# Expert weights of a mixture-of-experts stage: broadcast through TensorE or by DMA from SBUF rows

## The chip, the core and the metric

The kernel runs on one core of a Trainium2 chip. Its engines are TensorE (PE in the profile), VectorE (DVE), ScalarE (ACT), GpSimd (POOL) and SyncE (SP, which here only issues transfers), beside 16 DMA engines. The metric is the device time of one execution in microseconds (us), as the median over runs.

## The reference

Two layers act on 1024 tokens (16 sequences of 64) of width 128. Each has a gated cross attention and a gated feed-forward part. Layer 0: attention of 2 heads with layer norms and masks, then a quantised feed-forward with a convolution over tokens. Layer 1: attention of 16 heads, then a mixture of 8 routed experts and one shared. The change is in this last part:

```python
scores = sigmoid(xf @ gate_w.T)                       # 1024 tokens x 8 experts
_, sel = top_k(scores + expert_bias, 2)               # two experts for each token
top_scores = take_along_axis(scores, sel, axis=1)
...
routed = xf[tok_idx] * scores_sorted[:, None]         # x times its weight
for e in range(8):
    h = silu(routed @ w1[e].T) * (routed @ w3[e].T)
    out_r = out_r + where(expert_ids == e, h @ w2[e].T, 0)
shared = silu(xf @ sw1.T) * (xf @ sw3.T) @ sw2.T
out = shared.at[tok_idx].add(out_r * scores_sorted[:, None])
```

The second multiplication by the weight can be made on either factor ahead of w2, as the silu takes only the first.

## The kernel before

Nothing is gathered: every expert is computed for all tokens, and a token's weight is zero for experts that it isn't sent to. Activations stand transposed, with features on the 128 partitions and tokens along the row. The tokens are cut into two halves g of 512, and e runs over 0 (the shared expert) and 1 to 8.

For each half the steps are these. `xT3` transposes the normed x on TensorE. `gate` multiplies it with the router's weights, `gsig` (ScalarE) is a tanh, and `router` (VectorE) makes of it `cw`: 128 tokens on the partitions, 8 weights for each of 4 tiles. It also splits each weight into three bf16 parts, side by side in `cs`. `cwT` transposes `cs` on TensorE, and `cwT_out` (ScalarE) copies the 24 rows to SBUF. For each expert, `cwb` then multiplies the 24 rows by a selecting matrix of ones (`sel`), which puts the sum of the three parts of expert e's row, 512 tokens long, on all 128 partitions of a PSUM bank. `xs` (VectorE, L873 and L874) waits for it and makes two products: `xs` = x times weight and `xs2` = x times weight squared. `G` multiplies w1 with `xs`, `U` multiplies w3 with `xs2`, `silu` (ScalarE, L638) acts on G, `hid` (VectorE, L884) multiplies the two, and `f1` multiplies the result by w2 and adds up over the experts in PSUM. `f1b` is the last expert's second part. `out` (VectorE, L892) adds x, and SP writes the result to DRAM.

G and U are 512 columns wide in float32, and each shows as two matmul records (two passes); an f1 is four products of 128 columns, with eight records. The matmuls of nearly all steps are issued by one helper line, L904, and most transposes by L900; so steps are told apart by their operands: `bank<-v,wc` is a G or U of a routed expert, `bank<-xT,wc` one of the shared expert, `bank<-w,yz` an f1, `bank<-cwT,sel` a cwb. `bank<-w_o,layer` is the output projection y1 of the last attention, `bank<-layer,v` its product pv1 of probabilities and values. `v` holds xs and xs2 here, `yz` the silu and hid buffers.

The order of the steps on each engine is written out in four tables (PE, ACT, DVE, POOL), and PE_BANKS gives the PSUM bank of each TensorE step. An engine takes its steps strictly in its table's order and waits at a step until that step's inputs are there and its buffer is free. xs and xs2 have three buffers, so three experts can be multiplied ahead. SP issues its transfers in the order of its own code, each after its waits. Of those at the start, the context ctxT and its weights wc (L341 among them) fill 96 partitions, as the context is 96 wide; w_q, w_o and the convolution's taps, which follow, fill 128. The taps (L344) are one row of 3 KB in DRAM that is read once for each partition.

Of the kernel before, what the change touches and what calls it, by code (L numbers as in the profile page):

```python
# [6 lines left out]
    kT1.1.0 v1.1.0 v1.3.1 s2b.1 xT1.0 qT1.0.5 qT1.0.0 qT1.0.2 f0.1 qT1.0.6 qT1.0.7 qT1.0.1 qT1.0.4 qT1.0.3 xT1.1 S1.1
    qT1.1.7 qT1.1.2 S1.0 qT1.1.4 qT1.1.3 qT1.1.5 qT1.1.6 S1.2 P1T.2 qT1.1.1 P1T.0 qT1.1.0 S1.3 S1.4 P1T.3 S1.5 P1T.1
    pv1.1 pv1.0 P1T.6 y1.1 P1T.7 y1.0 pv1.3 P1T.4 S1.6 P1T.5 y1.3 P1T.11 pv1.2 P1T.8 S1.7 P1T.9 P1T.10 y1.2 pv1.5
    P1T.12 pv1.4 y1.5 P1T.13 P1T.14 y1.4 xT3.0 P1T.15 pv1.6 gate.0 pv1.7 y1.6 y1.7 cwT.0 U.0.0 cwb.0.1 cwb.0.5 cwb.0.3  # L10
    cwb.0.6 cwb.0.4 G.0.0 U.0.1 G.0.1 G.0.3 U.0.3 xT3.1 cwb.0.2 f1.0.0 G.0.4 gate.1 G.0.2 U.0.4 U.0.6 U.0.2 G.1.0
    G.0.6 f1.0.1 cwT.1 cwb.0.8 f1.0.2 G.0.5 U.0.5 cwb.1.2 f1.0.3 cwb.1.4 cwb.1.1 cwb.0.7 f1.0.4 G.0.8 U.0.8 G.0.7
    U.1.1 U.0.7 G.1.1 f1.0.5 G.1.2 f1.0.6 U.1.4 f1.0.7 U.1.2 f1.0.8 cwb.1.8 cwb.1.6 f1b.0 U.1.0 G.1.4 cwb.1.5 f1.1.0
    cwb.1.3 cwb.1.7 f1.1.1 G.1.5 U.1.5 G.1.3 f1.1.2 U.1.3 G.1.8 U.1.7 f1.1.3 G.1.6 f1.1.4 U.1.6 f1.1.5 G.1.7 f1.1.6
    U.1.8 f1.1.7 f1.1.8 f1b.1
"""
ACT = """
    kT1_out.0.1 kT1_out.0.2 kT1_out.0.5 kT1_out.0.4 kT1_out.0.0 gates kT1_out.0.3 kT1_out.0.7 kT1_out.0.6 kT1_out.1.7
    kT1_out.1.1 v1_out.3.0 lnT_out.0 v1_out.6.1 v1_out.2.1 cnT_out.0 kT1_out.1.6 sq.3 sq.2 sq.0 sq.1 lnT_out.1
    cnT_out.1 v1_out.5.1 kT1_out.1.2 sq.4 sq.5 qkT0_out.2 sq.7 qkT0_out.3 qkT0_out.1 qkT0_out.0 sq.6 v0_out.2  # L20
    qkT0_out.4 exp0.0 qkT0_out.5 exp0.1 qkT0_out.6 qkT0_out.7 v0_out.1 P0T_out.0 kT1_out.1.4 v0_out.0 P0T_out.1 exp0.2
    oT0_out.0.0 oT0_out.0.1 exp0.3 v1_out.0.0 P0T_out.2 v0_out.3 kT1_out.1.5 v1_out.1.1 kT1_out.1.3 v1_out.7.1 ln1.0
    v1_out.7.0 P0T_out.3 v1_out.0.1 v1_out.5.0 oT0_out.1.1 oT0_out.1.0 v1_out.6.0 xqT_out.0 yb.0.1 yb.0.0 ln1.1
    silu0.0.1 silu0.0.3 v1_out.4.0 silu0.0.2 silu0.0.0 v1_out.2.0 xqT_out.1 v1_out.4.1 yb.1.1 silu0.1.2 yb.1.0
    silu0.1.1 silu0.1.0 silu0.1.3 kT1_out.1.0 v1_out.1.0 v1_out.3.1 xT1_out.0 qT1_out.0.5 qT1_out.0.0 qT1_out.0.2
    qT1_out.0.6 qT1_out.0.7 qT1_out.0.1 qT1_out.0.4 qT1_out.0.3 xT1_out.1 qT1_out.1.7 qT1_out.1.2 exp1.2 qT1_out.1.4
    qT1_out.1.3 exp1.0 qT1_out.1.5 qT1_out.1.6 exp1.3 P1T_out.2 exp1.1 qT1_out.1.1 P1T_out.0 qT1_out.1.0 exp1.4 exp1.6
    P1T_out.3 exp1.7 P1T_out.1 oT1_out.1.0 oT1_out.1.1 oT1_out.0.0 P1T_out.6 oT1_out.0.1 exp1.5 P1T_out.7 exp1.11
    exp1.10 oT1_out.3.0 P1T_out.4 oT1_out.3.1 exp1.8 P1T_out.5 exp1.9 P1T_out.11 oT1_out.2.0 oT1_out.2.1 P1T_out.8
    exp1.12 P1T_out.9 P1T_out.10 exp1.13 exp1.14 oT1_out.5.0 oT1_out.5.1 oT1_out.4.0 P1T_out.12 exp1.15 oT1_out.4.1  # L30
    P1T_out.13 P1T_out.14 xT3_out.0 P1T_out.15 oT1_out.6.0 oT1_out.6.1 gsig.0 oT1_out.7.1 oT1_out.7.0 cwT_out.0
    silu.0.0 silu.0.1 silu.0.3 xT3_out.1 silu.0.4 gsig.1 silu.0.2 silu.0.6 cwT_out.1 silu.1.0 silu.0.5 silu.0.8
# [6 lines left out]
    conv.1.1 amc.1.2 conv.1.0 x2.0 stats.2.0 amc.1.1 amc.1.0 amc.1.3 am2.1 xnorm.2.0 zq.1 x2.1 stats.2.1 xnorm.2.1
    max1.3 max1.2 sub1.2 sub1.3 max1.0 sub1.0 sum1.2 rcp1.2 max1.1 sum1.0 rcp1.0 sub1.1 max1.5 max1.4 sum1.3 sub1.4  # L40
    sum1.1 rcp1.3 rcp1.1 max1.6 sub1.6 max1.7 sub1.7 sum1.6 sub1.5 rcp1.6 sum1.7 max1.8 rcp1.7 max1.11 max1.9 max1.10
    sum1.4 sum1.5 sub1.11 rcp1.4 sub1.10 x3.1 x3.0 rcp1.5 sum1.11 rcp1.11 sum1.10 sub1.8 max1.13 sub1.9 sum1.8 rcp1.8
    sum1.9 x3.3 rcp1.9 rcp1.10 max1.12 stats3.0 sub1.12 stats3.3 max1.14 sum1.12 sub1.13 rcp1.12 sub1.14 sum1.13 x3.2
    rcp1.13 sum1.14 rcp1.14 stats3.2 max1.15 sub1.15 stats3.1 x3.5 sum1.15 rcp1.15 xnorm.3.0 stats3.5 x3.4 stats3.4
    router.0 x3.6 stats3.6 x3.7 stats3.7 xs.0.1 xs.0.3 xnorm.3.1 hid.0.0 hid.0.1 xs.0.4 xs.0.2 hid.0.3 xs.0.6 router.1
    hid.0.2 xs.0.5 hid.0.4 hid.0.6 hid.0.5 xs.0.8 xs.0.7 xs.1.1 hid.0.8 xs.1.2 xs.1.4 hid.0.7 hid.1.1 hid.1.2 out.0.0
    out.0.1 hid.1.0 xs.1.5 hid.1.4 xs.1.3 xs.1.7 xs.1.8 hid.1.5 hid.1.3 xs.1.6 hid.1.6 hid.1.7 hid.1.8 out.1.0 out.1.1
# [1124 lines left out]
```

## Time and profile before

| | |
|---|---|
| median of 3 runs | 199.94 us (199.81 to 200.73) |
| profiled execution, its own time | 200.57 us |
| its span, from first to last instruction | 198.8 us |
| TensorE busy | 190.4 us, 96% of the span |
| VectorE busy | 141.6 us, 71% |
| ScalarE busy | 110.5 us, 56% |
| GpSimd busy | 64.0 us, 32% |

The profile is of one execution, whose time lies 0.63 us above the median of the runs. Between its span and its time lie 1.77 us. An engine's busy time is the sum of its records; matmuls overlap in the pipeline and each record is longer than the pitch at which they follow, so TensorE's cost of a step is read from the distance of starts.

### The profile page before, as it was taken

Reading aid. Unit: us, or ns where it says so; the run is one execution under the profiler, and the core shown is the slowest. Engines: PE = TensorE matmul, PEld = TensorE weight load, DVE = VectorE, ACT = ScalarE, POOL = GpSimd, SP = SyncE. Lnnn points to the kernel's source line nnn. Section 1 sums busy time; section 2 is a strip of 40 time slices with the busy share of each in tenths; the row PEclk is TensorE's granted clock in tenths of the full one; section 3 lists DMA queues with packets and bytes.
Section 4 is the critical chain, followed back from the end, with each engine's and each line's share of the span. In section 5 each row is a group of like instructions: output and inputs, shape, how many; then the busy total and the mean of one; then the engine's idle time right before and its main releaser. Section 6 shows DMA issues by size and latency. Waiting matters only on the chain.

```text
span 198.8 us, 5182 instructions
## 1 busy us (share of the span) xinstructions
PE 190.4 (96%) x2112; PEld 126.0 (63%) x2112; DVE 141.6 (71%) x352; ACT 110.5 (56%) x225; POOL 64.0 (32%) x78
## 2 busy tenths in 40 slices
...
DMA packets 3657, 7.20 MB, mean 36 GB/s; under 512 B 369, under 2 KB 1874, under 8 KB 3634
## 3 DMA queue, kind: packets, MB, share of 16 engines
...
q14 instruction: 6, 0.05, 0.1%
...
## 4 chain that ended last, share of the span: by engine, by line
PE 80%; DVE 7%; ACT 6%; POOL 3%; issue 2%; DVEq 0%
PE bank L904 68%; PE bank L900 9%; ACT layer L529 2%; PE bank L909 2%; ACT xn L548 2%; DVE xn L651 1%; POOL rs L432 1%; DVE stats L669 1%; DVE x L748 1%; ACT L577 1%; POOL xb L451 1%; DVE x L798 1%; POOL rs L435 1%; PE bank L1031 0%; DVE conv_ws L716 0%
## 5 line engine op out<-in xcount | busy, mean ns | idle before, releaser
L638 ACT ACTIVATE yz<-bank 128x512 f32<-128x512 f32 x18 | 10.6, 597 | 36.5 <-PE bank L904 36.3
L904 PE MATMUL bank<-v,wc 128*128 128x512 f32 x64 | 30.3, 595 | 0.0
L473 POOL TENSOR_TENSOR layer<-layer,rr 128x512 f32<-128x512 f32 x16 | 16.5, 1045 | 24.4 <-DVE rr L825 24.4
L904 PEld LDWEIGHTS bank<-w,yz 128*128 128x128 f32 x144 | 18.3, 191 | 7.6 <-issue 6.5
L884 DVE TENSOR_TENSOR yz<-yz,bank 128x512 f32<-128x512 f32 x18 | 12.3, 685 | 10.8 <-PE bank L904 7.0
L904 PE MATMUL bank<-w,yz 128*128 128x128 f32 x144 | 19.9, 281 | 0.0
L904 PEld LDWEIGHTS bank<-v,wc 128*128 128x128 f32 x64 | 11.2, 191 | 9.2 <-issue 8.8
L900 PE MATMUL bank<-ident,layer 128*128 128x128 f32 x104 | 15.9, 280 | 0.7 <-POOL layer L468 0.6
L904 PE MATMUL bank<-ctxT,wc 96*128 96x512 f32 x32 | 15.3, 600 | 0.6 <-issue 0.6
L904 PE MATMUL bank<-xT,w_q 128*128 128x512 f32 x32 | 15.1, 603 | 0.7 <-issue 0.7
L904 PE MATMUL bank<-wc,ctxT 96*128 96x512 f32 x32 | 15.6, 596 | 0.0
L904 PE MATMUL bank<-w_o,layer 128*128 128x128 f32 x128 | 15.6, 277 | 0.0
L904 PEld LDWEIGHTS bank<-w_o,layer 128*128 128x128 f32 x128 | 14.8, 192 | 0.1
L900 PEld LDWEIGHTS bank<-ident,layer 128*128 128x128 f32 x104 | 11.3, 141 | 3.2 <-issue 2.1
L873 DVE TENSOR_TENSOR v<-xT,bank 128x512 f32<-128x512 f32 x16 | 10.9, 682 | 3.3 <-PE bank L904 3.3
L591 ACT ACTIVATE yz<-bank 128x512 f32<-128x512 f32 x16 | 9.5, 595 | 6.1 <-PE bank L904 5.9
L503 ACT ACTIVATE kT<-bank 128x512 f32<-128x512 f32 x16 | 9.7, 604 | 5.7 <-PE bank L904 5.7
L804 DVE TENSOR_REDUCE nm<-bank 128x8 f32<-128x512 f32 x16 | 10.5, 675 | 3.3 <-PE bank L904 3.3
L614 ACT ACTIVATE layer<-bank 128x512 f32<-128x512 f32 x16 | 8.9, 595 | 4.8 <-PE bank L904 4.8
L595 ACT ACTIVATE layer<-layer 128x512 f32<-128x512 f32 x16 | 10.1, 630 | 2.4 <-DVE layer L816 2.3
L874 DVE TENSOR_TENSOR v<-v,bank 128x512 f32<-128x512 f32 x16 | 11.0, 687 | 0.6
L816 DVE TENSOR_TENSOR layer<-bank,nm 128x512 f32<-128x512 f32 x16 | 10.8, 680 | 0.8 <-PE bank L900 0.4
...
## 6 DMA issues: line engine op xcount, KB each, us to landing
...
out_dram<-xq SPq DMA_DIRECT2D x4, 128.0 KB, 1.8
...
```

The source lines that it names most:

```text
L473: done(pool.tensor_tensor(e, e, rr1[:, u, :].unsqueeze(2).broadcast_to([P, C1, HD]), ALU.mult), *step)
L503: done(act.activation(kT1[:, g, c, :], ps("kT1", g, c)[:, :], ACT.Copy), *step)
L591: done(act.activation(qT1[:, g, c, :], ps("qT1", g, c)[:, :], ACT.Copy), *step)
L595: done(act.activation(E1[:, u % 4, :], E1[:, u % 4, :], ACT.Exp, scale=HD**-0.5), *step)
L638: done(act.activation(sl[:, i % 3, :], ps("G", g, e)[:, :], ACT.Silu), *step)
L804: done(dve.tensor_reduce(nm1[:, u, :], grouped(ps("S1", u // 2, n=u % 2)[:, :], HD), AX.X, ALU.max, negate=True), *step)
L816: done(dve.tensor_tensor(grouped(E1[:, u % 4, :], HD), grouped(ps("S1", u // 2, n=u % 2)[:, :], HD), nm1[:, u, :].unsqueeze(2).broadcast_t ...
L873: link(dve.tensor_tensor(xs[:, i % 3, :], xT3[:, half_tokens(g)], b[:, :], ALU.mult))
L874: done(dve.tensor_tensor(xs2[:, i % 3, :], xs[:, i % 3, :], b[:, :], ALU.mult), *step)
L884: done(dve.tensor_tensor(hd[:, i % 4, :], sl[:, i % 3, :], ps("U", g, e)[:, :], ALU.mult), *step)
L900: i = pe.transpose(out[0:n_out, n * P:(n + 1) * P], src, ident[:, :])
L904: return pe.matmul(out, lhsT, rhs, start=start, stop=stop, skip_group_check=True)
```

## The change

The split into three bf16 parts, the second identity matrix and the selecting matrix are gone. `cwT` transposes the float32 weights themselves, to 8 rows, and `cwT_out` copies these to SBUF. The 16 `cwb` matmuls are gone too. In their place SP issues 16 transfers, 8 for each half: transfer e reads row e-1 of `cwT` (one partition, 512 float32, 2 KB) once for each partition and writes it to all 128 partitions of `cwb`, which lies where the keys kT1 of the attention were. Each has its own semaphore. `xs` waits for it and makes its two products from SBUF alone. All four order tables and the bank table are new, from the first step on.

```diff
+        cwb = kT1
...
-        cs = sb("cs", [P, T, 24], bf16)
-        cwT = sb("cwT", [24, T * P], bf16)
+        cwT = sb("cwT", [E, T * P])
...
+            for g in range(2):
+                for t in tiles(g):
+                    need(sp, "S1", t)
+                need(sp, "cwT_out", g)
+                for e in range(1, EN):
+                    sp.dma_start(cwb[:, g, e - 1, :], cwT[e - 1:e, half_tokens(g)].unsqueeze(1).broadcast_to([1, P, HN])
+                                 ).then_inc(s[f"in_cw{g}_{e}"], 16)
...
-                    link(dve.scalar_tensor_tensor(cw[:, tt, :], rank[:, tt, :], 2.0, sc[:, tt, :], ALU.is_lt,
-                                                  ALU.mult))
-
-                    link(dve.tensor_copy(cs[:, tt, 0:8], cw[:, tt, :]))
-                    link(dve.tensor_tensor(cres[:, tt, :], cw[:, tt, :], cs[:, tt, 0:8], ALU.subtract))
-                    link(dve.tensor_copy(cs[:, tt, 8:16], cres[:, tt, :]))
-                    done(dve.tensor_tensor(cs[:, tt, 16:24], cres[:, tt, :], cs[:, tt, 8:16], ALU.subtract), *step)
+                    done(dve.scalar_tensor_tensor(cw[:, tt, :], rank[:, tt, :], 2.0, sc[:, tt, :], ALU.is_lt,
+                                                  ALU.mult), *step)
...
-                    dve.wait_ge(*at["cwb", g, e])
...
-                    b = ps("cwb", g, e)
-                    link(dve.tensor_tensor(xs[:, i % 3, :], xT3[:, half_tokens(g)], b[:, :], ALU.mult))
-                    done(dve.tensor_tensor(xs2[:, i % 3, :], xs[:, i % 3, :], b[:, :], ALU.mult), *step)
+                    wait(dve, s[f"in_cw{g}_{e}"], 16)
+                    b = cwb[:, g, e - 1, :]
+                    link(dve.tensor_tensor(xs[:, i % 3, :], xT3[:, half_tokens(g)], b, ALU.mult))
+                    done(dve.tensor_tensor(xs2[:, i % 3, :], xs[:, i % 3, :], b, ALU.mult), *step)
...
-                        i = pe.transpose(out[0:24, m * HD:(m + 1) * HD].bitcast(bf16), cs[:, t, :], identb[:, :])
-                elif name == "cwb":
-
-                    g, e = a
-                    pe.wait_ge(*at["cwT_out", g])
-                    i = mm(out[:, :], sel[:, e - 1, :], cwT[:, half_tokens(g)])
+                        i = pe.transpose(out[0:E, m * P:(m + 1) * P], cw[:, t, :], ident[:, :])
```

On TensorE, the place where the first half's weights are transposed and the experts begin. Before (`bank<-identb,cs` is cwT, `bank<-ident,xn` is xT3 of the second half):

```order
L904 MATMUL bank<-w,xT 128x8 x4
L904 MATMUL bank<-layer,v 64x64 x32
L904 MATMUL bank<-w_o,layer 128x128 x16
L1098 MATMUL bank<-identb,cs 24x128 x4
L904 MATMUL bank<-xT,wc 128x512
L904 MATMUL bank<-cwT,sel 128x512 x5
L904 MATMUL bank<-xT,wc 128x512
L904 MATMUL bank<-v,wc 128x512 x4
L900 MATMUL bank<-ident,xn 128x128 x4
```

The same place of the changed kernel, whose helper lines are L893 and L889 (`bank<-w,xT` is the gate, `bank<-ident,layer` the transposes of probabilities, `bank<-ident,cw` the new cwT):

```order
L893 MATMUL bank<-w,xT 128x8 x4
L889 MATMUL bank<-ident,layer 128x128 x12
L893 MATMUL bank<-layer,v 64x64 x64
L1086 MATMUL bank<-ident,cw 8x128 x4
L893 MATMUL bank<-w_o,layer 128x128 x16
L893 MATMUL bank<-xT,wc 128x512
L893 MATMUL bank<-v,wc 128x512 x2
L893 MATMUL bank<-xT,wc 128x512
L893 MATMUL bank<-v,wc 128x512
L889 MATMUL bank<-ident,xn 128x128 x4
```

The transposes of the weights stand ahead of the last two output projections instead of behind them, twelve transposes and one more pv1 stand between them and the gate, and the five cwb are gone.

On SP, the end of its queue in the changed kernel (w1, w3, the weights' transfers, the results):

```order
L360 DMA wc<-in_w_dram 128x1152
L361 DMA wc<-in_w_dram 128x1152
L368 DMA kT<-cwT 128x1x512 x16
L374 DMA out_dram<-xq 128x2x128 x4
L126 UNCONDITIONAL_BRANCH
```

Before, the four transfers of the result followed the two of w1 and w3 directly; now 16 others stand between them.

## Rows read from the trace of the kernel before

**Rows 1.** Windows: stretch, each engine's busy us, granted clock, DMA share, GB/s.
```profile
0.00:132.49 132.49, 127.09 (x1685) 85.56 (x1685) 97.13 (x260) 93.23 (x195) 62.70 (x76) 1.00 0.15 50
132.49:198.84 66.35, 63.35 (x428) 40.39 (x428) 44.50 (x93) 17.25 (x30) 1.26 (x2) 1.00 0.03 9
```

**Rows 2.** Chain that ended last, in order of time: start, us, what.
```profile
147.57 0.44 PE bank L900 x4
...
157.53 37.88 PE bank L904 x180
...
195.62 0.48 DVE xq L892
```

**Rows 3.** Timeline of PE from 135 us: start, us, what.
```profile
135.59 1.16 PE L904 MATMUL bank<-layer,v 64*64 64x64 f32 x64
...
136.68 3.84 PE L904 MATMUL bank<-w_o,layer 128*128 128x128 f32 x32
...
140.45 0.39 PE L1098 MATMUL bank<-identb,cs 128*24 128x128 bf16 x4
...
141.83 1.25 PE L904 MATMUL bank<-cwT,sel 24*128 24x512 bf16 x5
...
143.01 1.12 PE L904 MATMUL bank<-xT,wc 128*128 128x512 f32 x2
...
179.16 0.60 PE L904 MATMUL bank<-cwT,sel 24*128 24x512 bf16 x2
...
179.69 1.16 PE L904 MATMUL bank<-w,yz 128*128 128x128 f32 x8
...
192.87 1.02 PE L904 MATMUL bank<-v,wc 128*128 128x512 f32 x2
...
193.74 2.10 PE L904 MATMUL bank<-w,yz 128*128 128x128 f32 x16
```

**Rows 4.** Groups by form: busy us, mean ns of one, idle before.
```profile
L873 DVE TENSOR_TENSOR v<-xT,bank 128x512 f32<-128x512 f32 x16 | 10.9, 682 | 3.3 <-PE bank L904 3.3
...
L760 DVE TENSOR_TENSOR xq<-xn,inv_x 128x512 f32<-128x512 f32 x2 | 1.4, 692 | 0.1
...
L904 PE MATMUL bank<-cwT,sel 24*128 24x512 bf16 x16 | 4.8, 379 | 0.0
```

**Rows 5.** Timeline of DVE and ACT around the first router.
```profile
135.94 0.18 DVE L841 TENSOR_SCALAR sc<-ez 128x32 f32<-128x32 f32 x1 [2.32 <-ACT ez L622]
...
138.55 0.19 DVE L852 SCALAR_TENSOR_TENSOR cw<-rank,sc 128x32 f32<-128x32 f32 x1
...
139.44 0.19 DVE L858 TENSOR_TENSOR cs<-cres,cs 128x32 bf16<-128x32 f32 x1
...
140.88 0.59 ACT L626 ACTIVATE cwT<-bank 24x512 bf16<-24x512 bf16 x1 [2.98 <-PE bank L1098]
```

**Rows 6.** Timeline of SP's DMA issues.
```profile
4.20 0.60 SPq L341 DMA_DIRECT2D wc<-in_wc_dram  x1
...
5.89 0.49 SPq L344 DMA_DIRECT2D yz<-in_rows_dram  x1
```

**Rows 7.** DMA issues by line: KB each, median us from issue to landing.
```profile
out_dram<-xq SPq DMA_DIRECT2D x4, 128.0 KB, 1.8
...
wc<-in_wc_dram SPq DMA_DIRECT2D x1, 384.0 KB, 9.2
...
yz<-in_rows_dram SPq DMA_DIRECT2D x1, 384.0 KB, 11.1
```

**Rows 8.** Windows of three stretches with transfers, columns as in group 1.
```profile
11.00:12.50 1.50, 1.50 (x5) 0.48 (x4) 1.50 (x6) 0.98 (x3) 1.40 (x2) 1.00 1.01 247
13.00:15.50 2.50, 2.50 (x11) 1.25 (x10) 1.75 (x6) 1.49 (x4) 2.25 (x4) 1.00 1.01 404
82.25:83.00 0.75, 0.75 (x3) 0.38 (x2) 0.72 (x1) 0.49 (x2) 0.00 (x0) 1.00 1.01 412
```

**Rows 9.** Timeline of PE's first matmuls.
```profile
1.10 3.63 PE L909 MATMUL bank<-idle 128*128 128x256 bf16 x18 [1.10 <-DVE idle L654]
```

More of the change, by code:

```diff
@@ L7 @@
[L7 to L15, printed above, removed]
+    kT1.0.3 kT1.0.2 kT1.0.7 kT1.0.6 kT1.0.1 kT1.0.4 kT1.0.0 kT1.0.5 cnT.0 kT1.1.1 v1.6.0 lnT.0 v1.2.0 cnT.1 qk0.0
+    qk0.1 lnT.1 qk0.2 qk0.3 qk0.6 v0.2 qk0.5 qk0.4 qkT0.0 qkT0.1 qk0.7 v1.3.1 qkT0.3 qkT0.2 v0.3 S0.0 qkT0.4 qkT0.5
@@ new lines @@
+    v0.1 qkT0.6 kT1.1.0 qkT0.7 v1.5.0 wsum v0.0 P0T.0 S0.1 P0T.1 kT1.1.3 pv0.0 v1.5.1 y0.0 P0T.3 v1.0.1 v1.1.0 P0T.2
+    v1.3.0 kT1.1.5 pv0.1 v1.2.1 v1.4.1 kT1.1.6 y0.1 xqT.0 kT1.1.2 h0.0.0 h0.0.1 h0.0.2 h0.0.3 v1.4.0 zT.0.0 zT.0.1
+    xqT.1 zT.0.3 zT.0.2 h0.1.3 s2b.0 h0.1.1 h0.1.0 h0.1.2 zT.1.3 f0.0 zT.1.2 v1.7.0 zT.1.1 zT.1.0 kT1.1.7 v1.1.1
+    v1.6.1 v1.0.0 s2b.1 xT1.0 v1.7.1 qT1.0.2 qT1.0.5 qT1.0.7 f0.1 qT1.0.6 qT1.0.1 qT1.0.4 qT1.0.3 qT1.0.0 kT1.1.4
+    xT1.1 S1.1 qT1.1.4 qT1.1.2 S1.0 S1.3 qT1.1.0 qT1.1.1 qT1.1.5 P1T.2 qT1.1.3 qT1.1.7 P1T.3 S1.2 P1T.0 P1T.1 pv1.1
@@ new lines @@
+    qT1.1.6 pv1.0 S1.4 S1.5 P1T.7 y1.1 P1T.4 S1.7 P1T.6 P1T.5 y1.0 pv1.3 pv1.2 S1.6 P1T.10 P1T.9 y1.2 P1T.8 P1T.11
+    y1.3 pv1.5 pv1.4 P1T.13 y1.5 xT3.0 y1.4 gate.0 P1T.12 P1T.15 P1T.14 pv1.6 pv1.7 cwT.0 y1.6 y1.7 G.0.0 U.0.1 G.0.1
+    U.0.0 G.0.2 xT3.1 U.0.2 f1.0.0 gate.1 G.0.3 f1.0.1 G.0.5 U.0.5 f1.0.2 cwT.1 G.1.0 U.0.3 G.0.8 G.0.4 U.0.4 G.0.6
+    U.1.0 f1.0.3 G.0.7 f1.0.4 U.0.7 U.0.6 f1.0.5 U.0.8 G.1.1 U.1.1 f1.0.6 G.1.2 f1.0.7 f1.1.0 G.1.4 f1.0.8 G.1.3 f1b.0
+    f1.1.1 U.1.2 U.1.3 U.1.4 f1.1.2 G.1.5 U.1.5 f1.1.3 G.1.7 f1.1.4 U.1.7 G.1.6 U.1.6 f1.1.5 G.1.8 f1.1.6 U.1.8 f1.1.7
@@ L16 @@
+    f1.1.8 f1b.1
 """
 ACT = """
[L18 to L32, printed above, removed]
@@ new lines @@
+    exp0.2 v1_out.5.1 P0T_out.3 kT1_out.1.0 v1_out.0.1 v1_out.1.0 P0T_out.2 v1_out.3.0 ln1.0 kT1_out.1.5 oT0_out.1.0
+    v1_out.2.1 oT0_out.1.1 v1_out.4.1 kT1_out.1.6 xqT_out.0 kT1_out.1.2 yb.0.0 yb.0.1 ln1.1 silu0.0.0 silu0.0.1
+    silu0.0.3 v1_out.4.0 silu0.0.2 xqT_out.1 silu0.1.3 yb.1.1 yb.1.0 silu0.1.2 silu0.1.1 silu0.1.0 v1_out.7.0
+    kT1_out.1.7 v1_out.1.1 v1_out.6.1 v1_out.0.0 xT1_out.0 v1_out.7.1 qT1_out.0.2 qT1_out.0.5 qT1_out.0.7 qT1_out.0.6
+    qT1_out.0.1 qT1_out.0.4 qT1_out.0.3 qT1_out.0.0 kT1_out.1.4 xT1_out.1 qT1_out.1.4 exp1.2 qT1_out.1.2 exp1.3 exp1.0
@@ new lines @@
+    qT1_out.1.0 qT1_out.1.1 qT1_out.1.5 P1T_out.2 exp1.1 qT1_out.1.3 qT1_out.1.7 P1T_out.3 exp1.7 P1T_out.0 P1T_out.1
+    exp1.6 oT1_out.1.0 oT1_out.1.1 qT1_out.1.6 exp1.5 exp1.4 oT1_out.0.1 oT1_out.0.0 P1T_out.7 exp1.11 P1T_out.4
+    exp1.8 P1T_out.6 P1T_out.5 exp1.10 exp1.9 oT1_out.3.0 oT1_out.3.1 oT1_out.2.1 oT1_out.2.0 P1T_out.10 P1T_out.9
+    exp1.14 exp1.13 P1T_out.8 P1T_out.11 exp1.15 exp1.12 oT1_out.5.1 oT1_out.5.0 oT1_out.4.0 oT1_out.4.1 P1T_out.13
+    xT3_out.0 gsig.0 P1T_out.12 P1T_out.15 P1T_out.14 oT1_out.6.0 oT1_out.6.1 oT1_out.7.0 cwT_out.0 oT1_out.7.1
@@ L34 @@
+    silu.0.0 silu.0.1 silu.0.2 xT3_out.1 gsig.1 silu.0.3 silu.0.5 cwT_out.1 silu.0.8 silu.0.4 silu.0.6 silu.0.7
+    silu.1.0 silu.1.1 silu.1.2 silu.1.4 silu.1.3 silu.1.5 silu.1.7 silu.1.6 silu.1.8
 """
 DVE = """
-    stats.0.0 gq stats.0.1 mask xnorm.0.0 wabs cnorm.0 xnorm.0.1 cnorm.1 ssr.3 ssr.2 ssr.0 ssr.1 nqk.2 nqk.3 ssr.4
-    ssr.5 nqk.1 nqk.0 ssr.7 nqk.4 ssr.6 nqk.5 max0.0 max0.1 nqk.6 rcp0.0 nqk.7 rcp0.1 wquant max0.2 max0.3 rcp0.2 x1.0
-    stats.1.0 rcp0.3 quant.0 x1.1 stats.1.1 conv.0.1 conv.0.0 quant.1 amc.0.3 amc.0.1 amc.0.2 amc.0.0 am2.0 zq.0
@@ L39 @@
[L39 to L47, printed above, removed]
+    stats.0.0 stats.0.1 cnorm.0 xnorm.0.0 cnorm.1 xnorm.0.1 mask ssr.0 ssr.1 gq wabs ssr.2 ssr.3 ssr.6 nqk.0 nqk.1
@@ new lines @@
+    ssr.5 ssr.4 nqk.3 nqk.2 ssr.7 nqk.4 nqk.5 max0.0 nqk.6 max0.1 nqk.7 rcp0.0 rcp0.1 wquant max0.3 max0.2 rcp0.3
+    rcp0.2 x1.0 stats.1.0 quant.0 x1.1 stats.1.1 conv.0.0 conv.0.1 quant.1 amc.0.0 amc.0.1 amc.0.3 amc.0.2 am2.0 zq.0
+    conv.1.1 conv.1.0 amc.1.3 x2.0 amc.1.2 stats.2.0 amc.1.0 amc.1.1 am2.1 xnorm.2.0 zq.1 x2.1 stats.2.1 xnorm.2.1
+    max1.2 sub1.2 max1.3 sub1.3 max1.0 sum1.2 sub1.0 rcp1.2 max1.1 sum1.3 max1.7 rcp1.3 sub1.1 sum1.0 rcp1.0 sum1.1
+    rcp1.1 sub1.7 max1.6 max1.5 sub1.6 max1.4 sum1.7 sum1.6 rcp1.7 sub1.5 rcp1.6 sub1.4 sum1.5 sum1.4 rcp1.5 rcp1.4
@@ new lines @@
+    max1.9 max1.11 max1.10 sub1.11 max1.8 x3.1 sub1.8 sum1.11 max1.15 sub1.10 sub1.9 stats3.1 sum1.10 x3.0 sum1.9
+    rcp1.10 stats3.0 rcp1.9 rcp1.11 sum1.8 rcp1.8 max1.14 max1.13 sub1.14 sub1.13 max1.12 sum1.14 sum1.13 rcp1.14 x3.2
+    sub1.15 sub1.12 stats3.2 rcp1.13 x3.3 stats3.3 sum1.12 rcp1.12 sum1.15 rcp1.15 xnorm.3.0 x3.5 stats3.5 x3.4
+    stats3.4 router.0 x3.6 stats3.6 xs.0.1 x3.7 stats3.7 xs.0.2 xnorm.3.1 hid.0.1 hid.0.0 xs.0.3 hid.0.2 xs.0.5
+    router.1 hid.0.5 xs.0.8 xs.0.4 hid.0.3 xs.0.6 hid.0.4 xs.0.7 hid.0.7 xs.1.1 hid.0.6 hid.0.8 xs.1.2 hid.1.0 hid.1.1
@@ L48 @@
+    xs.1.4 xs.1.3 out.0.0 out.0.1 hid.1.2 xs.1.5 hid.1.4 hid.1.3 xs.1.7 xs.1.8 xs.1.6 hid.1.5 hid.1.7 hid.1.6 hid.1.8
+    out.1.0 out.1.1
 """
 POOL = """
-    consts0 consts2 rstd.0.0 biases rstd.0.1 consts1 xb.0.1 xb.0.0 rq.1 rq.0 rq.2 rq.3 norm0.0 norm0.1 wtap norm0.2
-    rstd.1.0 norm0.3 rstd.1.1 tap.0.1 tap.0.0 tap.1.1 tap.1.0 xb.1.0 rstd.2.0 xb.1.1 rstd.2.1 norm1.2 norm1.0 norm1.3
-    norm1.1 norm1.6 norm1.7 norm1.4 norm1.5 norm1.11 norm1.8 norm1.9 norm1.10 norm1.12 norm1.13 norm1.14 rstd.3.0
@@ L97 @@
            "qT1": "qT1_out", "S1": "sub1", "P1T": "P1T_out", "pv1": "oT1_out", "y1": "x3", "xT3": "xT3_out",
-           "gate": "gsig", "cwT": "cwT_out", "cwb": "xs", "G": "silu", "U": "hid", "f1": "out"}
+           "gate": "gsig", "cwT": "cwT_out", "G": "silu", "U": "hid", "f1": "out"}
 def results(step):
@@ L159, in build_program @@
         ident = sb("ident", [P, P])
-        identb = sb("identb", [P, P], bf16)
         onesf = sb("onesf", [P, P])
```

38 lines of the change are left out of this document (13 added, 25 removed), and 9 rows, old and new, of the table PE_BANKS.

## The prediction, on record before the result was known

> **What bounds the kernel now.** I read the stages first [rows 1]. From 132.49 us on, where x of the first half is transposed for the experts, TensorE is busy 63.35 of 66.35 us, and the 3.0 us that are missing lie behind its last matmul. VectorE is busy 44.50 us, ScalarE 17.25, the DMA engines 3%. The chain [rows 2] says the same: it stays on TensorE to 195.41 us, its last piece alone 37.88 us, and only then passes to VectorE's `out` at 195.62 and the last transfer. So this stage costs what TensorE does in it, and 16 of its matmuls are the broadcasts that the change takes out. Ahead of the stage TensorE lacks 132.49 - 127.09 = 5.4 us.
>
> **What is removed.** The 16 `cwb` stand in eight stretches. The first holds five and takes from 141.83 to 143.01, the last holds two and takes from 179.16 to 179.69 [rows 3]; all eight come to 4.25 us of distance between starts. That is less than the 4.8 us of busy time in the group [rows 4], since records overlap. The transposes of the weights become float32: four of the bf16 kind take 0.32 us, the distance between the start at 140.45 and the next step, four float32 ones 0.44 [rows 2], so two halves give back 0.24 us. TensorE's net saving is 4.0 us. VectorE loses four small instructions per router: it now ends with the one at 138.55 instead of that at 139.44, 0.9 us sooner, 2.8 us after its start at 135.94 [rows 5]. That is beside the path wherever TensorE is full.
>
> **What VectorE's products cost.** The first product took 682 ns with the weights in PSUM; the nearest instruction with both inputs in SBUF takes 692 [rows 4]. 32 of them cost 0.3 us more in all, on an engine with over 20 us to spare. There is no gain here, and no loss.
>
> **When the first transfer can start.** In the new order y1.6 and y1.7 stand behind `cwT`. They took 140.45 - 136.68 = 3.77 us [rows 3], so TensorE gets to cwT at about 136.7. Between gate and cwT stand three groups of transposes (3 x 0.44) and two pv1 (1.09 each by the row at 135.59), 3.5 us; gsig and the shortened router need 0.35 + 2.8 = 3.15, and are ready in time. Before, the copy to SBUF ended at 141.47, 1.02 us after cwT began [rows 5]; with 0.12 for the longer transposes and up to 0.3 behind another copy on ScalarE, SP issues at about 138.1. A write of 128 KB lands 1.8 us after its issue [rows 7], of which its data take 0.3 at the full rate, so 1.5 is fixed.
>
> **What a transfer costs.** This is the term that decides, and no row shows a transfer whose source is one SBUF partition. Each moves 128 x 2 KB = 262,144 bytes. The bound from below is the full rate of the 16 DMA engines, 404 to 412 GB/s [rows 8]: 0.64 us each. The taps speak for it: one DRAM row read 128 times, issued at 5.89 and landed 11.1 us later [rows 6, 7], so it is part of the traffic in the stretch at 404 GB/s, and reading one source over and over did not slow it. But that source was DRAM. What SBUF's side gives shows in the stretch before: at 11.0 to 12.5 us the traffic is the transfers to 96 partitions (wc, issued at 4.20, landed 9.2 us later), and the rate is 247 GB/s with the DMA engines just as busy, 1.01 against 1.01. So the engines were not the limit; with a quarter of the partitions left out the rate fell by 39%. SBUF's side gives a rate by the set of partitions that is touched. The source here is the smallest set there is. The bound from above is one partition's equal share of 404 GB/s, 3.2 GB/s: 83 us each. Between these ends, 130 apart, I take one sixteenth of the best mean rate, 412/16 = 25.75 GB/s, what one of the 16 engines moves, as an estimate that a single source keeps one such path filled: 10.2 us a transfer. It is a choice, nearer to the row at 247 GB/s, which is on SBUF's side, than to the taps' row, which is not.
>
> The Trainium skill bears on this on two pages. "SBUF — State Buffer", section "Door 1: the DMA port swizzle", says that transfers reach the partitions through 16 ports of eight partitions each, that only the ports touched count, and that partitions 0 to 3 alone got 27.6 GB/s. Partitions 0 to 3 hold four rows of cwT and 4 to 7 the other four, on one port each, so by it a transfer would take 9.6 us, and the sum below would be 309 us. That the trace's 96-partition stretch is slower agrees with it. The same page's table of doors and its closing rules name about 436 GB/s for SBUF to SBUF, by which a transfer would take 0.6 us; that is the hidden case below.
>
> **The sum.** The queue of SP takes the transfers in order, and 16 x 10.2 = 162.9 us, since those of the second half are issued long before the first eight are done. The last lands at 138.1 + 1.5 + 162.9 = 302.5 us. It is row 8 of the second half, and behind it stand two pairs of products on VectorE (xs.1.8, then xs.1.6, 2 x 1.4), then four G or U (0.87 each, 192.87 to 193.74 [rows 3]) and four f1 (about 1.0 each: the sixteen passes from 193.74 are two of them). That is 2.8 + 3.5 + 4.0 = 10.3 us to the last product, and from there to the end 198.84 - 195.41 = 3.4. The span would be 316.2 us. The execution's own time was 1.77 over its span, and 0.63 over the median of the runs: 316.2 + 1.8 - 0.6 = 317 us. The 4.0 us saved on TensorE vanish in waiting. New orders ahead of the experts can move the start by at most what TensorE lacks there, 5.4 us, either way; I take nothing. TensorE would idle 7 us in each 10. Its first matmuls, after idling, are 18 of 256 columns in 3.6 us [rows 9], 0.20 us each, while a cwb of 512 columns takes about the same: half the rate. If the clock falls so in the pauses, the tail costs up to 7.5 us more. With a pace within 7% of mine, and the clock, this case spans 305 to 340.
>
> **The rivals.**
> - *The transfers run at the full rate and are hidden* (0.29). The first would land at 138.1 + 1.5 + 0.64 = 140.3 and its products end at 141.7; TensorE has y1.6, y1.7 and the shared G (3.77 + 0.87) behind cwT and reaches the first routed U at 141.8, just in time. After that an expert uses 2 x 0.87 + 0.95 = 2.7 us, and a transfer takes 0.64. Then the saving stands: 200.57 - 4.0 - 0.63 = 195.9 us, 193.5 to 199 with the orders. The taps' row speaks for it, the 96-partition row against it. The point of decision is the pace: TensorE's stage without cwb is some 50.6 us, for 16 transfers 3.2 us each, or 83 GB/s. Slower transfers than that set the end.
> - *Hidden, but the gain is used up by a late first transfer or worse new orders* (0.05): two us of wait before U.0.1 and two at the front give 200.
> - *Two or more sources' worth at once* (0.06): at 51.5 GB/s, 5.1 us each, the last lands at 221 and the time is 236.
> - *A single partition gives less than a sixteenth* (0.06): at half of it 20.4 us each, 326 us for all, 480 us.
>
> **How the numbers follow.** The slow case at one sixteenth has 0.54, and gives the forecast, 317 us. To hold eight in ten the range must take in the hidden cases: 194 to 340. Of this, 305 to 340 is the likeliest case alone. Within 0.5% is what a measurement can tell from no change, 1 us here. Faster by more: 0.29; the same: 0.04; slower: 0.54 + 0.06 + 0.06, and 0.01 from the hidden case that turned bad, 0.67.
>
> **What would show it.** In the changed kernel's trace: transfers `kT<-cwT` of about 10 us each in the traffic, with 25 to 27 GB/s and all 16 DMA engines busy; VectorE's first product of each expert waiting for a DMA; TensorE busy about three tenths from 145 us on, perhaps at half clock; the products at 690 ns; the first issue near 138 us. The forecast is wrong if transfers land within 3 us of each other, TensorE stays full to the end, and that end comes near 191 us.

## The result

The changed kernel takes 294.78 us as the median of 4 runs (294.46 to 295.78); the kernel before took 200.25 us on the same chip. The ratio is 1.473, with a 95% interval of 1.467 to 1.478: 94.5 us slower. The forecast was 317 us, and slower.

The page of the changed kernel's profile: its span, the engines' busy time, three of its strips of 40 slices, and the shares of the chain by engine.

```profile
span 292.7 us, 5138 instructions
...
PE 202.1 (69%) x2096; PEld 133.9 (46%) x2096; DVE 139.9 (48%) x344; ACT 109.6 (37%) x225; POOL 58.2 (20%) x72
...
PE   7999999999999998989153650360069470960095
...
PEclk9999999999999999999857755585559966695589
...
GB/s 213 349 65 3 2 2 9 75 0 0 0 2 165 6 2 4 2 2 10 27 27 27 27 30 37 27 27 28 43 29 27 29 31 48 27 27 27 38 24 38
...
PE 33%; SPq 26%; DMA 20%; DVE 8%; POOL 5%; issue 4%; ACT 4%; DVEq 0%; POOLq 0%
```

TensorE's busy share was 96% before and is 69% now. From the twentieth slice on the traffic stands at 27 GB/s in slice after slice, and PEclk, which stood at 9 everywhere before, falls to 5 and 6. SP's DMA issues and the transfers themselves now hold 46% of the chain, where before it was on TensorE to its end [rows 2].

Who waited for whom in the changed kernel (us in total, times, longest):

```profile
ACT yz L632 <- PE bank L893: 126.2, 16, 22.9
...
DVE v L862 <- DMA kT<-cwT: 95.3, 10, 20.8
...
PE bank L893 <- DVE v L863: 81.5, 10, 19.7
```

Read these from the middle line: VectorE waits 95 us for the transfers, TensorE 82 us for VectorE's products, ScalarE 126 us for TensorE. It is one wait that is handed on.

The chain in order of time (start, us, what), from the first transfer's issue to the end:

```profile
136.30 0.55 SPq L368
...
136.90 0.59 SPq L368
...
137.54 6.77 SPq L368
...
144.35 9.60 SPq L368
...
154.00 32.01 DMA kT<-cwT
...
252.93 26.27 DMA kT<-cwT
...
279.32 0.70 DVE v L862
...
282.22 6.96 PE bank L893 x36
...
289.40 0.48 DVE xq L881
```

The first two issues take 0.55 and 0.59 us; from the third on an issue lasts 6.8 to 9.65 us, about as long as a transfer, as SP can't put out more before the queues take them. The last landing is at 279.20 us (252.93 + 26.27), and the work behind it ends at 292.65.

Three windows (columns as in the rows of before): transfers of the first rows, transfers alone, and the tail.

```profile
138.00:146.00 8.00, 2.37 (x16) 1.54 (x14) 0.59 (x3) 0.60 (x1) 0.00 (x0) 0.88 0.91 28
176.00:181.00 5.00, 0.00 (x0) 0.00 (x0) 0.00 (x0) 0.00 (x0) 0.00 (x0) 0.50 0.94 29
279.20:292.65 13.45, 10.22 (x51) 6.80 (x49) 6.12 (x10) 1.79 (x3) 0.00 (x0) 0.95 0.08 22
```

28 and 29 GB/s, while the 16 DMA engines are busy 91 to 94% of the time, nearly as busy as in the stretch at 404 GB/s before [rows 8]. They are occupied, but move little; the first two experiments show that they wait for their source. In the window without a matmul the granted clock is 0.50, the lower of the two levels (1.2 GHz); the tail had 0.95.

Of the smaller steps: TensorE reached the transposes of the weights at 134.99 us, and took 0.44 us for them,

```profile
134.99 0.60 PE L1086 MATMUL bank<-ident,cw 128*8 128x128 f32 x4
...
135.43 4.08 PE L893 MATMUL bank<-w_o,layer 128*128 128x128 f32 x32
```

and VectorE's two products with all inputs in SBUF, by form, took 690 and 692 ns, against 682 for the first before [rows 4]:

```profile
L862 DVE TENSOR_TENSOR v<-xT,kT 128x512 f32<-128x512 f32 x16 | 11.0, 690 | 95.5 <-DMA kT<-cwT 95.3 <-PE bank L893 0.2
...
L863 DVE TENSOR_TENSOR v<-v,kT 128x512 f32<-128x512 f32 x16 | 11.1, 692 | 0.6
```

### The profile page after: what moved, and what is told of

It is laid out like the page before. It is cut to its first block, busy times and chain, and to the rows that moved or that the text cites. A ratio compares the mean times of both kernels' runs of the same rounds, so it can differ in the third digit from the quotient of the medians.

```text
span 292.7 us, 5138 instructions
## 1 busy us (share of the span) xinstructions
PE 202.1 (69%) x2096; PEld 133.9 (46%) x2096; DVE 139.9 (48%) x344; ACT 109.6 (37%) x225; POOL 58.2 (20%) x72
## 4 chain that ended last, share of the span: by engine, by line
PE 33%; SPq 26%; DMA 20%; DVE 8%; POOL 5%; issue 4%; ACT 4%; DVEq 0%; POOLq 0%
PE bank L893 27%; SPq L368 26%; DMA kT<-cwT 20%; PE bank L889 5%; POOL rq L438 2%; PE bank L898 1%; ACT layer L524 1%; DVE yz L782 1%; POOL yz L457 1%; DVE layer L810 1%; DVE v L863 1%; DVE v L862 1%; DVE xn L645 0%; ACT xn L543 0%; DVE yz L784 0%
## 5 line engine op out<-in xcount | busy, mean ns | idle before, releaser
L893 PE MATMUL bank<-v,wc 128*128 128x512 f32 x64 | 44.1, 812 | 81.5 <-DVE v L863 81.5
L893 PEld LDWEIGHTS bank<-v,wc 128*128 128x128 f32 x64 | 13.9, 249 | 95.1 <-issue 94.6
L862 DVE TENSOR_TENSOR v<-xT,kT 128x512 f32<-128x512 f32 x16 | 11.0, 690 | 95.5 <-DMA kT<-cwT 95.3
L893 PEld LDWEIGHTS bank<-w,yz 128*128 128x128 f32 x144 | 23.8, 236 | 11.6 <-issue 10.5
L893 PE MATMUL bank<-w,yz 128*128 128x128 f32 x144 | 23.2, 317 | 0.0
L893 PE MATMUL bank<-wc,ctxT 96*128 96x512 f32 x32 | 15.9, 599 | 0.0
L893 PE MATMUL bank<-ctxT,wc 96*128 96x512 f32 x32 | 15.3, 595 | 0.7 <-issue 0.7
L893 PE MATMUL bank<-w_o,layer 128*128 128x128 f32 x128 | 15.7, 275 | 0.1
L889 PE MATMUL bank<-ident,layer 128*128 128x128 f32 x104 | 15.2, 278 | 0.7 <-DVE layer L727 0.6
L893 PE MATMUL bank<-xT,w_q 128*128 128x512 f32 x32 | 15.2, 606 | 0.0
L893 PEld LDWEIGHTS bank<-w_o,layer 128*128 128x128 f32 x128 | 14.9, 192 | 0.3 <-issue 0.2
L889 PEld LDWEIGHTS bank<-ident,layer 128*128 128x128 f32 x104 | 11.6, 142 | 4.7 <-DVE layer L727 1.4
L863 DVE TENSOR_TENSOR v<-v,kT 128x512 f32<-128x512 f32 x16 | 11.1, 692 | 0.6
L645 DVE TENSOR_SCALAR xn<-x,mv,rs 128x128 f32<-128x128 f32 x24 | 10.1, 481 | 1.6 <-POOL rs L430 1.5
L893 PE MATMUL bank<-lnT,yz 128*128 128x504 f32 (+1 forms) x24 | 10.8, 591 | 0.0
```

The costliest lines, as they stand in the source:

```text
L645: return dve.tensor_scalar(dst[:, t, :], src[:, t, :], mv[:, k, t, 0:1], rs[:, k + 1, t:t + 1], ALU.subtract, ALU.mult)
L862: link(dve.tensor_tensor(xs[:, i % 3, :], xT3[:, half_tokens(g)], b, ALU.mult))
L863: done(dve.tensor_tensor(xs2[:, i % 3, :], xs[:, i % 3, :], b, ALU.mult), *step)
L889: i = pe.transpose(out[0:n_out, n * P:(n + 1) * P], src, ident[:, :])
L893: return pe.matmul(out, lhsT, rhs, start=start, stop=stop, skip_group_check=True)
```

## The experiments

All of them start from the changed kernel. The question was what limits the transfers: the source (one SBUF partition, or the group of partitions around it), the target and its neighbours in time, or a price for each packet or transfer. A second question was what the change is worth when that limit is gone. A "path" below is what a group of source partitions shares; how wide the groups are is told by the rates.

**A source in DRAM.** The transfers read a row of an input instead, so the weights are left out.

```diff
-  sp.dma_start(cwb[:, g, e - 1, :], cwT[e - 1:e, half_tokens(g)].unsqueeze(1).broadcast_to([1, P, HN])
+  sp.dma_start(cwb[:, g, e - 1, :], rows_d[:, 268:268 + HN].broadcast_to([P, HN])
```

> The 16 transfers keep their waits, their size and their target, but read a 2 KB row of an input in DRAM instead of a row of cwT, so the real weights are left out. Source theory (one SBUF partition, or the group of partitions it belongs to, gives only about 27 GB/s to all engines together): the pace falls to 0.6 us and the time to 195 to 199 us. Target theory (writing 256 KB to all partitions while the engines work is what is slow): it stays near 295 us.

Measured: 196.55 us, ratio to the kernel before 0.984 (0.979 to 0.989). Two windows while its transfers run:

```profile
139.00:145.00 6.00, 4.53 (x17) 2.29 (x16) 3.39 (x7) 1.19 (x2) 1.90 (x2) 1.00 0.90 160
145.00:150.00 5.00, 4.61 (x26) 2.97 (x26) 4.87 (x11) 1.39 (x3) 0.03 (x1) 1.00 0.98 163
```

Same target, same packets, same waits, and 98 us less. The target theory falls. The rate is 160 GB/s, not 404: the same 2 KB of DRAM read over and over by 16 transfers is slower than the loads before, but fast enough to be hidden.

**Sixteen copies in SBUF.** The router writes its 8 weights 16 times side by side (one more instruction), the transpose makes 128 rows of them for nearly the same TensorE time (0.47 us to the next step instead of 0.44), and each transfer reads 16 partitions, eight apart.

```diff
-  done(dve.scalar_tensor_tensor(cw[:, tt, :], rank[:, tt, :], 2.0, sc[:, tt, :], ALU.is_lt, ALU.mult), *step)
+  link(dve.scalar_tensor_tensor(rank[:, tt, :], rank[:, tt, :], 2.0, sc[:, tt, :], ALU.is_lt, ALU.mult))
+  done(dve.tensor_copy(cw[:, tt, :, :], rank[:, tt, :].unsqueeze(2).broadcast_to([P, HALF, 16, E])), *step)
...
-  i = pe.transpose(out[0:E, m * P:(m + 1) * P], cw[:, t, :], ident[:, :])
+  i = pe.transpose(out[0:128, m * P:(m + 1) * P], cw[:, t, :, :].rearrange("p a b -> p (a b)"), ident[:, :])
...
-  sp.dma_start(cwb[:, g, e - 1, :], cwT[e - 1:e, half_tokens(g)].unsqueeze(1).broadcast_to([1, P, HN])
+  sp.dma_start(cwb[:, g, e - 1, :], cwT[e - 1:P:E, half_tokens(g)].unsqueeze(1).broadcast_to([16, E, HN])
```

> The transpose makes 16 copies of the 8 weight rows, expert e on partitions e-1, e+7, e+15 and so on, and each transfer reads all 16 copies, 8 times each; the router gets one more copy instruction of 0.4 to 0.7 us. Source theory by groups of partitions: a transfer reads from 8 groups at once, 1.2 us each, hidden, 196 to 200 us. Theory that any SBUF source read in 2 KB pieces is slow, or the target: near 295 us.

Measured: 196.54 us, ratio 0.982 (0.978 to 0.985): 1.8% under the kernel before and a third under the changed one. Two windows of its transfers:

```profile
139.00:140.00 1.00, 1.00 (x11) 1.00 (x10) 0.18 (x1) 0.00 (x0) 0.00 (x0) 1.00 0.95 199
141.00:142.00 1.00, 0.00 (x0) 0.03 (x1) 0.97 (x3) 0.53 (x1) 0.00 (x0) 1.00 0.98 197
```

199 and 197 GB/s, seven times the rate from one partition, from the same memory in the same packets. So neither SBUF as a source nor the count of packets was the limit. Its first transfer, on SP, TensorE, VectorE and again TensorE:

```profile
137.19 8.40 SPq L368 DMA_DIRECT2D kT<-cwT  x8
...
139.87 1.02 PE L894 MATMUL bank<-xT,wc 128*128 128x512 f32 x2
...
140.44 0.69 DVE L863 TENSOR_TENSOR v<-xT,kT 128x512 f32<-128x512 f32 x1 [1.25 <-DMA kT<-cwT]
...
142.00 1.96 PE L894 MATMUL bank<-v,wc 128*128 128x512 f32 x4 [1.10 <-DVE v L864]
```

Issued at 137.19, its products could begin at 140.44. TensorE had run out of covered work and waited 1.10 us for them.

**Sixteen copies close together.** The same, but expert e's copies are on 16 consecutive partitions.

```diff
-  sp.dma_start(cwb[:, g, e - 1, :], cwT[e - 1:P:E, half_tokens(g)].unsqueeze(1).broadcast_to([16, E, HN])
+  sp.dma_start(cwb[:, g, e - 1, :], cwT[16 * (e - 1):16 * e, half_tokens(g)].unsqueeze(1).broadcast_to([16, E, HN])
```

> As the kernel with 16 copies 8 partitions apart, but the 16 copies of expert e stand on the 16 consecutive partitions from 16(e-1) on, so on 4 groups of four instead of 8 groups of eight partitions. If the number of source partitions counts, a transfer runs as before, 196 to 199 GB/s and 1.3 us. If groups count, half of that, 105 to 110 GB/s and 2.4 us each, still under what TensorE takes for an expert: the time stays at 196 to 198.5 us and only the rate in the windows and the first landing show it.

Measured: 199.01 us, ratio 0.991 (0.985 to 0.997). Windows from its first transfer on (issued at 138.44):

```profile
140.00:141.00 1.00, 1.00 (x11) 1.00 (x11) 0.44 (x2) 0.14 (x1) 0.00 (x0) 1.00 0.96 104
141.00:142.00 1.00, 1.00 (x5) 0.36 (x4) 0.00 (x0) 0.00 (x0) 0.00 (x0) 1.00 0.92 98
143.00:145.00 2.00, 0.51 (x2) 0.30 (x3) 1.90 (x5) 0.00 (x0) 0.00 (x0) 1.00 0.85 212
145.00:148.00 3.00, 3.00 (x6) 1.36 (x5) 2.04 (x6) 0.60 (x1) 1.93 (x2) 0.62 0.95 182
```

The first transfer, alone in the queues, runs at 104 and 98 GB/s, half of the kernel with copies eight apart, with as many source partitions. So partitions share paths: with 27 GB/s for one path, 16 neighbours offer about four of them, 16 that are eight apart about eight. From 143 us on the rate is 212 GB/s, as the next expert's copies lie on four other paths and two transfers overlap. The time was 1% above that of the better spread kernel by the ratios, and 0.5 us over what I had expected: its first products come 1.2 us later, TensorE waits 2.3 us instead of 1.1, and the clock in the last window is 0.62. In the profiled execution another 1.3 us is no effect of the copies: its first transfer was issued at 138.44 instead of 137.19, and it was as late in the first layer already.

**Another order of the same rows.**

```diff
-  for e in range(1, EN):
+  for e in (1, 5, 2, 6, 3, 7, 4, 8):
```

> The only edit is the order in which the 8 rows of a half are sent: 1, 5, 2, 6, 3, 7, 4, 8 instead of 1 to 8. Theory that partitions 0 to 3 share one path and 4 to 7 another, and that neighbours on different paths overlap at the change: the mean pace falls from 8.9 to 5 to 7.5 us and the time to 225 to 270 us. Theory that each partition alone is the limit: transfers already change partition every time, nothing changes, 295 us within 1%.

Measured: 247.94 us, ratio 1.239 (1.235 to 1.243): 47 us less than the changed kernel by the order alone. Two windows:

```profile
138.00:150.00 12.00, 2.61 (x14) 1.71 (x13) 2.33 (x7) 0.60 (x1) 0.00 (x0) 0.77 0.89 33
150.00:165.00 15.00, 8.71 (x14) 3.57 (x13) 3.69 (x9) 1.79 (x3) 1.26 (x2) 0.62 0.83 54
```

Once it is under way the rate is 54 GB/s, twice that of one row. Rows 1 to 4 lie on partitions 0 to 3 and rows 5 to 8 on 4 to 7; two transfers on different paths run at once, two on the same path don't.

**Half the bytes.** Each row is cut to 256 tokens, and the weights of the other tokens are left out.

```diff
-  sp.dma_start(cwb[:, g, e - 1, :], cwT[e - 1:e, half_tokens(g)].unsqueeze(1).broadcast_to([1, P, HN])
+  sp.dma_start(cwb[:, g, e - 1, 0:HN // 2], cwT[e - 1:e, g * HN:g * HN + HN // 2].unsqueeze(1).broadcast_to([1, P, HN // 2])
```

> Each transfer carries half a row, 256 tokens, 1 KB for each partition, in as many packets; the weights of the other tokens are left out. Theory of bytes from the source: the pace halves to about 4.5 us, the last lands near 136 + 1.5 + 72 = 209 us, and the time is 222 to 232 us. Theory of a price per packet or per transfer: 290 us or more.

Measured: 222.94 us, ratio 1.114 (1.108 to 1.120). Its first window:

```profile
138.00:150.00 12.00, 6.62 (x19) 3.01 (x18) 4.32 (x11) 1.19 (x2) 1.26 (x2) 0.86 0.82 27
```

As many transfers and packets, half the bytes, the same 27 GB/s. The price goes by bytes.

**One row on each path.** The router writes each weight four times, so that expert e's row comes to stand on partition 4(e-1), and the transfer reads that one partition.

```diff
-  sp.dma_start(cwb[:, g, e - 1, :], cwT[e - 1:e, half_tokens(g)].unsqueeze(1).broadcast_to([1, P, HN])
+  sp.dma_start(cwb[:, g, e - 1, :], cwT[4 * (e - 1):4 * (e - 1) + 1, half_tokens(g)].unsqueeze(1).broadcast_to([1, P, HN])
```

> One source partition for each transfer again, but row e on partition 4(e-1), so that each of the 8 rows is in another group and the order stays 1 to 8. Group theory: each transfer alone still gets 27 GB/s, but neighbours overlap at every change, as in the alternating order: 5 us of pace or less, 248 us at most; if the DMA engines take more than two transfers at once, down to 200 us. Theory of each partition alone or of the target: 295 us.

Measured: 237.56 us, ratio 1.183 (1.178 to 1.188). Two windows:

```profile
140.00:150.00 10.00, 0.87 (x3) 0.45 (x2) 1.91 (x4) 0.60 (x1) 0.00 (x0) 0.74 0.87 34
150.00:165.00 15.00, 12.70 (x40) 6.72 (x39) 5.80 (x13) 2.53 (x5) 1.27 (x2) 0.72 0.85 55
```

34, then 55 GB/s, not more, although each of the eight rows has a path of its own. So about two such transfers go on at a time and the third waits, whatever its source; the count is read from the rate alone, and what sets it was not tried; all transfers went out on SP's queue. By this, more than twice the rate of one path needs several paths inside each transfer, as in the kernel with 16 copies.

The time is 10 us under that of the alternating kernel, though the rate is the same and the last transfer lands at 222.1 us here and at 223.9 there. The difference is the tail. VectorE takes the second half's rows in the fixed order 1, 2, 4, 3, 5, 7, 8, 6, and in the alternating kernel row 4 was sent fifteenth, so the products of five other rows, four of which had landed before it, stood behind it:

```profile
219.41 0.69 DVE L862 TENSOR_TENSOR v<-xT,kT 128x512 f32<-128x512 f32 x1 [16.09 <-DMA kT<-cwT]
```

From the last landing to the end it was 22.3 us there, 13.5 here.

**The orders of before.** The kernel with 16 copies, with the four tables of the kernel before, less its 16 `cwb`:

```diff
-    y1.3 pv1.5 pv1.4 P1T.13 y1.5 xT3.0 y1.4 gate.0 P1T.12 P1T.15 P1T.14 pv1.6 pv1.7 cwT.0 y1.6 y1.7 G.0.0 U.0.1 G.0.1
+    P1T.12 pv1.4 y1.5 P1T.13 P1T.14 y1.4 xT3.0 P1T.15 pv1.6 gate.0 pv1.7 y1.6 y1.7 cwT.0 U.0.0 G.0.0 U.0.1 G.0.1
```

> The kernel with 16 copies, but in the orders of the kernel before, with only the 16 broadcasts taken out of TensorE's table. It tells what the new orders are worth once the transfers are fast. The transposes of the weights then stand behind y1.6 and y1.7, the first weights land near 144 us, and TensorE has only two shared steps to cover it: 2.5 to 3.5 us of wait. Expected 198 to 200 us; if the new orders were worth nothing, 196.5.

Measured: 203.66 us, ratio 1.011 (1.005 to 1.017), a miss by 4 us. Around its first transfer:

```profile
142.75 0.60 PE L1085 MATMUL bank<-ident,layer 128*128 128x128 f32 x4
...
144.07 8.73 SPq L366 DMA_DIRECT2D kT<-cwT  x8
...
147.38 0.69 DVE L861 TENSOR_TENSOR v<-xT,kT 128x512 f32<-128x512 f32 x1 [3.53 <-DMA kT<-cwT]
...
148.94 5.60 PE L892 MATMUL bank<-v,wc 128*128 128x512 f32 x8 [3.87 <-DVE v L862]
```

```profile
145.00:155.00 10.00, 6.03 (x15) 2.61 (x15) 6.38 (x13) 2.08 (x4) 0.38 (x1) 0.83 0.93 203
```

and eight passes of the same form in the kernel before, on TensorE:

```profile
143.97 3.60 PE L904 MATMUL bank<-v,wc 128*128 128x512 f32 x8
```

`cwT` stands behind y1.6 and y1.7, so two shared matmuls are all that covers the transfer. TensorE waits 3.87 us, then takes 5.60 us for eight passes that took 3.60 in the kernel before, and the granted clock of that window is 0.83. A second wait for products is 0.7 us; 4.6 together against 1.10 in the new orders is 3.5 us more, and the slow passes cost 2.0. That is 5.5 us, near the 6 us by which the timed kernels differ (1.011 against 0.982). The profiled spans differ by 8.1 (202.9 and 194.8), as this execution was also 3.3 us late ahead of the stage (143.19 against 139.87). 2.4 us of that it also lost against the kernel before, with whose tables it shares this front (139.08 against 136.68 for the last projections [rows 3]), so that part is not put down to the orders. I had left out that a pause costs clock.

**A shared step as cover.** In the kernel with 16 copies, TensorE's table gets U.0.0 ahead of U.0.1, and U.0.2 ahead of xT3.1. It was run twice, the second time beside the kernel that it was made from.

```diff
-    G.0.0 U.0.1 G.0.1 U.0.0 G.0.2 xT3.1 U.0.2 f1.0.0
+    G.0.0 U.0.0 U.0.1 G.0.1 G.0.2 U.0.2 xT3.1 f1.0.0
```

> The kernel with 16 copies and U.0.0 moved ahead of the first routed step, U.0.2 ahead of the second half's transposes. TensorE stood 1.1 us waiting for the first weights' products, and U.0.0 needs none. Expected 0.7 to 1.1 us less, 195.4 to 195.9 us; if the wait for the second half's norm only takes its place, 196.5 as before.

Measured: 197.53 us, ratio 0.983 (0.979 to 0.986).

> The kernel with 16 copies once more, unchanged, on the same chip as the next two and with five rounds. 1.8% under the kernel before, as in its first runs.

Measured: 196.82 us, ratio 0.981 (0.975 to 0.986).

> The kernel with U.0.0 and U.0.2 moved up, unchanged, beside the kernel that it was made from. In its trace TensorE's wait of 1.1 us for the first products had become 0.2 us, and one of 0.6 us for VectorE's hid stood behind. If these waits say what it is worth: 0.3 to 0.9 us less than the kernel with 16 copies. If something else took their place: the same within 0.3 us.

Measured: 196.28 us, ratio 0.975 (0.970 to 0.981). TensorE's longest wait for another engine behind its first matmul, and that for the experts' products:

```profile
PE bank L890 <- DVE xn L645: 1.1, 1, 1.1
...
PE bank L894 <- DVE v L864: 0.4, 2, 0.2
```

The waits for products are 0.4 us instead of 1.10. But the two intervals overlap, and the first run of this kernel showed no gain; so this stays open: between nothing and 1 us.

**The norm first.** As before, with x3.7 and its statistics ahead of xs.0.1 on VectorE.

```diff
-    router.0 x3.6 stats3.6 xs.0.1 x3.7 stats3.7 xs.0.2
+    router.0 x3.6 stats3.6 x3.7 stats3.7 xs.0.1 xs.0.2
```

> As the one with U.0.0 and U.0.2 moved up, with x3.7 and its statistics ahead of xs.0.1 on VectorE, so that GpSimd's and VectorE's work for the second half's norm starts some 1.4 us sooner, at the price of 0.4 us for xs.0.1. Expected: the 0.6 us in front of f1.0.0 goes and the first routed U waits 0.4 us more; equal to 0.4 us less than without it.

Measured: 197.33 us, ratio 0.979 (0.973 to 0.986), not to be told from the others. In its trace the 0.6 us in front of f1.0.0 is gone and the wait for products is 0.7 us instead of 0.4, as expected, but no gain in time is shown.

## Why the prediction came out as it did

- *What bounds the kernel.* Confirmed by the kernel with 16 copies: with the broadcasts gone from TensorE and the transfers hidden, it runs 3.6 us faster (200.13 to 196.54). The sum had 4.0, and gave 195.9 for this case. That the two lie so close is partly luck, as two things it had left out nearly cancel: in the profiled executions the stage from the first shared G or U to the end is only 3.1 us shorter (140.77 to 198.84 before, 139.87 to 194.8 with 16 copies), with 1.10 us of waiting in it, and 0.9 us was won ahead of the stage, where the forecast took nothing. In the orders of before the same transfers gave no saving at all.
- *The products and the router.* 692 ns was right for a product from SBUF (690 and 692), and it cost nothing, as VectorE waited anyway.
- *The first issue.* Forecast for 138.1 us, measured at 136.30. TensorE was at `cwT` at 134.99 instead of 136.7. Kernels with the same orders up to there reached it at 134.78 to 137.09 us, so most of this is what one execution differs from another by.
- *What a transfer costs.* This term was mis-sized by 6%. The mechanism was as forecast: one source partition is served at about a sixteenth of the full rate. But the sixteenth was a choice between bounds 130 apart, no row led to it, and that it came so close is partly luck. I took 25.75 GB/s and 10.2 us; the strip and the windows show 27 to 29 GB/s, and the second and third transfer of each group of four on one path landed 9.6 to 9.8 us behind the one before. With 9.6 us for 10.2 that is 9.3 us too much over 16 transfers. The page "SBUF — State Buffer" of the Trainium skill, section "Door 1: the DMA port swizzle", gives 27.6 GB/s for the first four partitions, and the trace agrees, with 27 to 29. By that page's 27.6 a transfer is estimated at 9.5 us and the recorded sum at 306.5 us, where the prediction wrote 9.6 and 309.
- *16 times that cost.* This step failed. It took the transfers for strictly one after another. The source passes three times from partitions 0 to 3 to partitions 4 to 7 or back, and there transfers on different paths overlap. It shows in the fourth transfer of each group of four on one path: they were issued at 144.35, 182.2, 218.96 and 252.93 and landed 33.4, 30.6, 27.7 and 26.3 us later, so the groups end 35.1, 33.9 and 32.5 us apart, where four transfers of 9.6 us make 38.4. (The lengths of SP's issues don't show it: those of 6.8 to 7.8 us in the chain are for the third, ninth, eleventh, fourteenth and fifteenth transfer, and only the ninth is at a change of path.) From the first issue to the last landing it took 142.9 us, where 164.4 were forecast: 21.5 us less, of which 9.3 are the rate and about 12 the overlap. The alternating order shows that overlap at its full size, 54 GB/s.
- *The tail.* 13.7 us forecast, 13.45 measured (279.20 to 292.65). The granted clock fell to 0.50 in the pauses, as I had allowed for. In the tail it was 0.81 over the first 3.8 us and 1.00 behind, and of the 7.5 us that I had allowed for in the range nothing shows.
- *The sum.* -1.8 for the first issue, -21.5 for the transfers, -0.3 for the tail make 292.7 of the forecast span of 316.2.
- *The evidence.* I chose the row of the 96-partition transfers over that of the taps. The choice turned out right, and the taps' row would have misled, as its source was DRAM: transfers from a DRAM row run hidden, though at 160 GB/s and not at 404. Why the 96-partition stretch is slow was not tried and stays open. The prediction says that this stretch agrees with the Trainium skill's count of ports, which does not hold: by the table of that section of its page "SBUF — State Buffer" partitions 0 to 95 reach all 16 ports, eight partitions on half of them and four on the others, so by the number of ports alone it would not be slower.
- *The rivals.* The hidden case failed on the rate: 27 GB/s, where 83 were needed. "Two at once" was priced at 236 us, with the last landing at 221. The two kernels that run at about that rate are the one with one row on each path (landing 222.1, 237.56 us) and the alternating one (landing 223.9, 247.94 us). The price was right for the first; the second has the long tail told above, which the rival did not foresee.
